# Layer 1's rotary halves: partition-swapping transfers in place of a second projection, and the queries' rotation on GpSimd

**Trace summary.** The page is one execution under the profiler, slowest core; times in us unless marked ns, Lnnn a source line. Parts: engine busy times, 40 slices in busy tenths (PEclk is TensorE's granted clock), DMA queues, the critical chain, the costliest instruction groups (busy, mean ns, idle before and its releaser), DMA issues.

```text
span 727.4 us, 14082 instructions
## 1 busy us (share of the span) xinstructions
PE 663.9 (91%) x5245; PEld 344.9 (47%) x5245; DVE 532.0 (73%) x949; ACT 404.9 (56%) x571; POOL 407.0 (56%) x597
## 2 busy tenths in 40 slices
PE   4489999999888998999999989999999998898997
PEld 3124343444223565766655633334334343365996
DVE  4778999998996593753554558899998988666454
ACT  2047777777775733333222247777777767744442
POOL 5543657676430164778754573756965734547544
PEclk9569999999997999999999999999999999999999
DMA  5829643552401454375653205348439460004311
GB/s 150 227 69 258 163 133 72 149 132 72 84 2 35 85 166 114 112 182 144 175 139 85 79 1 147 103 105 206 114 95 234 117 186 2 28 26 131 117 34 37
DMA packets 61943, 82.06 MB, mean 113 GB/s; under 512 B 6560, under 2 KB 46000, under 8 KB 59728
## 3 DMA queue, kind: packets, MB, share of 16 engines
q1 hardware_dynamic: 59840, 77.34, 40.9%
q0 software_dynamic: 1760, 3.62, 1.5%
q10 hardware_dynamic: 276, 0.21, 0.1%
HBM read 57.83 MB, written 25.80 MB: 115 GB/s over the span
## 4 chain that ended last, share of the span: by engine, by line
PE 67%; ACT 12%; DVE 12%; issue 4%; DMA 2%; POOL 2%; SPq 1%; DVEq 0%; ACTq 0%; POOLq 0%
PE pair L474 10%; ACT prob L877 10%; PE outs L596 7%; PE misc L487 6%; PE pair L348 6%; PE pair L442 5%; PE pair L350 5%; PE outs L487 5%; PE pair L349 5%; PE outs L380 3%; DVE negmax L1162 3%; PE misc L392 3%; PE outs L693 1%; PE misc L498 1%; PE pair L733 1%
## 5 line engine op out<-in xcount | busy, mean ns | idle before, releaser
L1162 DVE TENSOR_REDUCE negmax<-pair 128x2 f32<-128x1024 f32 x256 | 306.9, 1212 | 41.2 <-PE pair L442 39.5
L877 ACT ACTIVATE prob<-pair 128x1024 f32<-128x1024 f32 x256 | 260.9, 1024 | 99.4 <-PE pair L474 97.7
L474 PE MATMUL pair<-qstack,kstack 54*128 54x256 bf16 x1024 | 102.7, 279 | 23.7 <-ACT prob L877 23.4
L442 PE MATMUL pair<-kstack,qstack 51*128 51x512 bf16 (+1 forms) x512 | 102.6, 397 | 8.3 <-DVE negmax L1162 7.0
L1396 DVE TENSOR_TENSOR hid<-pair,silu 128x512 f32<-128x512 f32 x68 | 46.7, 688 | 74.8 <-PE pair L350 63.3
L474 PEld LDWEIGHTS pair<-qstack,kstack 54*128 54x128 bf16 x1024 | 30.1, 95 | 133.5 <-ACT prob L877 106.8
L1012 ACT ACTIVATE silu<-pair 128x512 f32<-128x512 f32 x68 | 40.6, 598 | 89.2 <-PE pair L350 89.0
L487 PE MATMUL outs<-prob,vaug 128*32 128x256 f32 x1024 | 86.2, 402 | 0.0
L487 PE MATMUL misc<-prob,vaug 128*32 128x256 f32 x1024 | 82.7, 398 | 1.5 <-DVE x L1190 1.3
L348 PE MATMUL pair<-xT,eh 128*128 128x512 f32 x136 | 71.8, 528 | 0.0
L596 PE MATMUL outs<-hid,down 128*128 128x512 f32 x136 | 69.5, 593 | 0.7 <-POOL hid L1811 0.7
(11 more groups left out here) (286 smaller groups left out, 1123.2 us busy)
## 6 DMA issues: line engine op xcount, KB each, us to landing
kstack<-k_terms SPq DMA_DIRECT2D x30, 384.0 KB
w_here<-w_rows SPq DMA_DIRECT2D x32, 256.0 KB, 4.8
w_there<-w_rows SPq DMA_DIRECT2D x32, 256.0 KB, 4.7
k_terms<-kparts SPq DMA_DIRECT2D x16, 384.0 KB, 2.6
qstack<-q_terms SPq DMA_DIRECT2D x30, 192.0 KB, 6.1
ctx_nat<-in_ctxT SPq DMA_DIRECT2D x16, 256.0 KB, 3.5
k_terms<-kparts SPq DMA_DIRECT2D x16, 256.0 KB, 3.0
w_nat<-in_L_gu SPq DMA_DIRECT2D x3, 1056.0 KB, 7.5
```

What stands on the lines that cost most here:

```text
L442: return nc.tensor.matmul(to, qstack[n % 3][rows, g, qt * P:(qt + 1) * P], kstack[n % 3][rows, g, :], start=True, stop=True)
L474: e = nc.tensor.matmul(bank[m + r][:, k * SQ:(k + 1) * SQ], kstack[n % 3][rows, g, (c + k) * P:(c + k + 1) * P], qstack[n % 3][rows, g, :] ...
L877: nc.scalar.activation(prob[:, quad % 2, 2 * g:2 * g + 2, c:c + 2, :].rearrange("p j c q -> p j (c q)"), pair[t_pair(n, step)][:, :, :], A ...
L1162: nc.vector.tensor_reduce(negmax[:, n % 2, 2 * g:2 * g + 2, qt], pair[score_pair(n, step)][:, :, :], AX.X, ALU.max, negate=True).then_inc( ...
```

**Starting point.**

- time, median of 3: 726.56 us (725.99 to 728.99)
- profiled execution: 728.74 us, span 727.4 us
- busy: TensorE / VectorE / ScalarE / GpSimd: 663.9 / 532.0 / 404.9 / 407.0 us
- share of the span: 91% / 73% / 56% / 56%
- chain that ended last: PE 67%, ACT 12%, DVE 12%, issue 4%, DMA 2%, POOL 2%
- mean granted clock of TensorE: 0.966
- hardware DMA queue q1: 77.34 MB, 40.9% of 16 engines

**Computes.**

```python
def _rotate_half(x):
    d = x.shape[-1] // 2
    return jnp.concatenate([-x[..., d:], x[..., :d]], axis=-1)
...
q = (query @ Wq.T + bq).reshape(B, Sq, H, Dh)
k = (key @ Wk.T + bk).reshape(B, Skv, H, Dh)
v = (value @ Wv.T + bv).reshape(B, Skv, H, Dh)
q = q * cq + _rotate_half(q) * sq_
k = k * ck + _rotate_half(k) * sk_
scores = jnp.einsum('bqhd,bkhd->bhqk', q, k) * scale
probs = jax.nn.softmax(scores, axis=-1)
ctx = jnp.einsum('bhqk,bkhd->bqhd', probs, v).reshape(B, Sq, H * Dh)
return ctx @ Wo.T + bo
```

**Patch.** Weights and biases with exchanged halves are gone (`wnat` holds 3 matrices in place of 5). Layer 1 projects once, as layer 0 does. Two transfers per batch copy the upper 64 partitions of the projected keys to the lower 64 of a second buffer and the lower to the upper; two more do so for the queries. ScalarE now copies layer 1's queries out of PSUM, and GpSimd does both products and the sum for the queries as for the keys. In the periods of both layers the four key projections stand at steps 11 to 14 (before: 12 to 15) and the turn of x at step 15 (before: 11). In the first FFN the projections, copies, rotations and transfers have other units. A helper `split_weights` joins two counters of weight splits and does the same work.

```diff
-def k_halves(n, which=0, half=1):
-    return 2 * (n if n < B else B + 2 * (n - B) + which) + half + 1
+def k_halves(n, half=1):
+    return 2 * n + half + 1
...  TensorE, k_project and q_project
-                e = nc.tensor.matmul(bank[m][:, keys], wnat[:, 1 + 2 * which, :], ctx_nat[:, n % 2, keys], start=True, stop=True)
+                e = nc.tensor.matmul(bank[m][:, keys], wnat[:, 1, :], ctx_nat[:, n % 2, keys], start=True, stop=True)
...
-                    if n < B:
-                        tok = slice(i * P, (i + 1) * P)
-                        e = nc.tensor.matmul(bank[m][:, tok], wnat[:, 0, :], xqT[:, tok], start=True, stop=True)
-                    else:
-                        e = nc.tensor.matmul(bank[m][:, i * SQ:(i + 1) * SQ], wnat[:, 2 * i, :], xqT[:, :], start=True, stop=True)
+                    tok = slice(i * P, (i + 1) * P)
+                    e = nc.tensor.matmul(bank[m][:, tok], wnat[:, 0, :], xqT[:, tok], start=True, stop=True)
...  TensorE, period
-                    if 0 <= b < B - 3 and step in (12, 13, 14, 15):
-                        k = step - 12
-                        if layer == 0:
-                            k_project(n + 3, m, 0, k, k + 1)
-                        else:
-                            k_project(n + 3, m, k // 2, 2 * (k % 2), 2 * (k % 2) + 2)
+                    if 0 <= b < B - 3 and step in (12, 13, 14):
+                        k_project(n + 3, m, step - 11, step - 10)
+                    if 0 <= b < B - 3 and step == 15:
+                        x_turn(n + 3, m)
...
                     if 0 <= b < B - 3 and step == 11:
-                        x_turn(n + 3, m)
+                        k_project(n + 3, m, 0, 1)
...  TensorE, ffn_0
-                    if m in (11, 12):
-                        k_project(B, M, m - 11)
+                    if m == 10:
+                        k_project(B, M)
...
-                    if m in (27, 28):
-                        k_project(B + 1, M, m - 27)
-                    if m in (46, 47):
-                        k_project(B + 2, M, m - 46)
+                    if m == 20:
+                        k_project(B + 1, M)
+                    if m == 46:
+                        k_project(B + 2, M)
...  ScalarE, ffn_0
-                    if m in (12, 13):
-                        copy_k(B, M, m - 12)
+                    if m == 11:
+                        copy_k(B, M)
...
-                    if m in (28, 29):
-                        copy_k(B + 1, M, m - 28)
+                    if m == 21:
+                        copy_k(B + 1, M)
+                    if m in (26, 32):
+                        copy_q(B + m // 32)
...  VectorE: rope_q and its calls are gone
-                for which in range(2):
-                    e = nc.vector.scalar_tensor_tensor(work[:, 2, which * SQ:(which + 1) * SQ], bank[m][:, which * SQ:(which + 1) * SQ],
-                                                       col[:, 2 * which:2 * which + 1], rope[:, which, 0:SQ], ALU.add, ALU.mult)
...  GpSimd
+            def rotate(part, whole, turned, table, roped, first, done):
+                if part < 2:
+                    at = (whole, turned)[part]
+                    nc.gpsimd.tensor_tensor(at, at, table[:, part, :], ALU.mult).then_inc(roped, 1)
+                else:
+                    pool.wait_ge(roped, 2 * first + 2)
+                    nc.gpsimd.tensor_tensor(whole, whole, turned, ALU.add).then_inc(done, 1)
             def rope_k(n, part):
                 pool.wait_ge(ld_w, 112)
+                pool.wait_ge(swapped_k, 32 * (n - B + 1))
+                rotate(part, work[:, 0, :], work[:, 1, :], rope, k_roped, n - B, k_turned)
+            def rope_q(n, part):
+                pool.wait_ge(swapped_q, 32 * (n - B + 1))
+                rotate(part, work[:, 2, 0:SQ], work[:, 2, SQ:2 * SQ], rope[:, :, 0:SQ], q_roped, n - B, q_turned)
...  DMA queue
+            def swap_k(n):
+                sp.wait_ge(k_copied, k_halves(n))
+                for r in range(2):
+                    nc.sync.dma_start(work[HALF * r:HALF * (r + 1), 1, :], work[HALF * (1 - r):HALF * (2 - r), 0, :]).then_inc(swapped_k, 16)
+            def swap_q(n):
+                sp.wait_ge(q_copied, n + 1)
+                for r in range(2):
+                    nc.sync.dma_start(work[HALF * r:HALF * (r + 1), 2, SQ:2 * SQ], work[HALF * (1 - r):HALF * (2 - r), 2, 0:SQ]).then_inc(swapped_q, 16)
...
             def period(layer, b):
                 n = B * layer + b
+                if layer and b < B - 2:
+                    swap_k(n + 2)
+                    swap_q(n + 2)
```

More of the change, by code:

```diff
@@ L174, in build @@
         warm = sbuf("warm", [P, 1], FP32)
-        wnat = sbuf("wnat", [P, 5, D], FP32)
-        col = sbuf("col", [P, 4], FP32)
+        wnat = sbuf("wnat", [P, 3, D], FP32)
+        col = sbuf("col", [P, 2], FP32)
         wo = sbuf("wo", [P, D], FP32)
@@ L308, in build @@
         x_normed_first, y_normed_last = sem("x_normed_first"), sem("y_normed_last")
+        swapped_k, swapped_q = sem("swapped_k"), sem("swapped_q")
         k_projected, k_copied, k_roped, k_turned = sem("k_projected"), sem("k_copied"), sem("k_roped"), sem("k_turned")
@@ L322, in build @@
         y_copied, y_high = sem("y_copied"), sem("y_high")
-        rt_hi, rt_lo, e_hi, e_low = sem("rt_hi"), sem("rt_lo"), sem("e_hi"), sem("e_low")
+        rt_hi, rt_lo, w_high, w_low = sem("rt_hi"), sem("rt_lo"), sem("w_high"), sem("w_low")
         logits_done, scored, routed, weights_set, w_turned, w_copied = (
@@ L329, in build @@
         sum_copied, sum_turned, sum_added = sem("sum_copied"), sem("sum_turned"), sem("sum_added")
-        gu_hi, gu_lo, gu_high, gu_low = sem("gu_hi"), sem("gu_lo"), sem("gu_high"), sem("gu_low")
+        gu_hi, gu_lo = sem("gu_hi"), sem("gu_lo")
         sg_done, su_done, ssilu_done, su_mul, sd_done = sem("sg_done"), sem("su_done"), sem("ssilu_done"), sem("su_mul"), sem("sd_done")
@@ L371, in bank_free, with k_project @@
                     pe.wait_ge(*left[n])
-            def k_project(n, m, which=0, first=0, last=4):
+            def k_project(n, m, first=0, last=4):
                 layer = n // B
@@ L379, in k_project @@
                 keys = slice(first * P, last * P)
-                e = nc.tensor.matmul(bank[m][:, keys], wnat[:, 1 + 2 * which, :], ctx_nat[:, n % 2, keys], start=True, stop=True)
+                e = nc.tensor.matmul(bank[m][:, keys], wnat[:, 1, :], ctx_nat[:, n % 2, keys], start=True, stop=True)
                 if last % 2 == 0:
                     e.then_inc(k_projected, last // 2 - first // 2)
-                    left[m] = k_copied, k_halves(n, which, last // 2 - 1)
+                    left[m] = k_copied, k_halves(n, last // 2 - 1)
             def v_project(n, m, first=0, last=KC):
@@ L391, in v_project @@
                     tok = slice(c * P, (c + 1) * P)
-                    e = nc.tensor.matmul(bank[m][:, tok], ctx_nat[:, n % 2, tok], wnat[:, 4, :], start=True, stop=True)
+                    e = nc.tensor.matmul(bank[m][:, tok], ctx_nat[:, n % 2, tok], wnat[:, 2, :], start=True, stop=True)
                 if last % 2 == 0:
@@ L421, in q_project @@
                 for i in parts:
-                    if n < B:
-                        tok = slice(i * P, (i + 1) * P)
-                        e = nc.tensor.matmul(bank[m][:, tok], wnat[:, 0, :], xqT[:, tok], start=True, stop=True)
-                    else:
-                        e = nc.tensor.matmul(bank[m][:, i * SQ:(i + 1) * SQ], wnat[:, 2 * i, :], xqT[:, :], start=True, stop=True)
+                    tok = slice(i * P, (i + 1) * P)
+                    e = nc.tensor.matmul(bank[m][:, tok], wnat[:, 0, :], xqT[:, tok], start=True, stop=True)
                 if i == 1:
                     e.then_inc(q_projected, 1)
-                    left[m] = (q_roped, n - B + 1) if n >= B else (q_copied, n + 1)
+                    left[m] = q_copied, n + 1
             def stacks_in(n, g):
@@ L608, in ffn_0 @@
             def ffn_0():
-                pe.wait_ge(e_low, EP + 1)
+                pe.wait_ge(w_low, EP + 1)
                 pe.wait_ge(ld_down, 16)
@@ L674, in shared_unit @@
                 xs = xT[:, 0, cols], xT[:, 1, cols]
-                pe.wait_ge(gu_low, 1)
+                pe.wait_ge(w_low, EP + 2)
                 pe.wait_ge(xT_lo, B + 2 * blk + 2)
@@ L798, in ffn_1 @@
                 finish_1(NB - 1)
-                pe.wait_ge(gu_low, len(GU_EARLY))
+                pe.wait_ge(w_low, EP + 1 + len(GU_EARLY))
                 pe.wait_ge(gu_lo, len(GU_LATE))
@@ L838, in scalar_program, with copy_k @@
             nc.scalar.activation(warm[:, :], rstd[:, 1, 0:1], ACT.Exp)
-            def copy_k(n, m, which=0, first=0, last=2):
-                act.wait_ge(k_projected, k_halves(n, which, last - 1))
+            def copy_k(n, m, first=0, last=2):
+                act.wait_ge(k_projected, k_halves(n, last - 1))
                 act.wait_ge(k_lo, n)
@@ L846, in copy_k @@
```

(109 more changed lines are left out.)

**Effect.** The kernel now needs 2.7% more time.

The changed kernel takes 746.09 us (median of 8 runs, 744.91 to 749.88) against 726.78 us for the kernel before in the same runs: the ratio is 1.027, with a 95% interval of 1.025 to 1.029. It is slower by 19 us.

A forecast was written before the change was run, and what follows sets the result against it. It took TensorE to set the pace in attention and bound the first FFN: 726.6 - 7.9 (five periods) - 0.4 (sixth) - 2.6 (first FFN) + 0.5 (swaps and GpSimd products) = 716.2 us, between 711.0 and 722.0.

The forecast's parts named there:

- TensorE's projections set the period: Layer 1's attention: single projections as in layer 0 save 1.6 us in each of five full periods, 7.9 us in all.
- I take their cost as hidden, perhaps 0.5 us in all: Added DMA swaps and two more 0.7 us GpSimd products a batch: hidden, as stacks are wanted only at next period's start.
- The strongest other way: Swap behind a 1 MB load holds GpSimd, stacks 3 us late in six periods, 734 us; slower by over 0.5%: 0.04.
- forecast 2.6 us shorter: First FFN: 2.4 us from key projections plus 0.9 from query projections, less 0.7 for a longer stall.
- The stall on the zero rows: First FFN: ScalarE's copy, one unit earlier, waits longer for the zero rows' transfers; 0.7 us charged.
- The key projections taken out: First FFN: three key projections go, 1.2 us each; the first gains nothing, leaving 2.4 us.

**Why the prediction was wrong.**

**The main cause.** The kernel became 19 us slower (746.1 against 726.8 us) because the change lengthened the path that prepares the next batches' stacks, and that path had 1 to 3 us of slack, by estimate, in a period of 26.4 us. A period cannot end before GpSimd has rotated and split keys and queries, the terms have gone through DRAM into the stacks, and the row maxima, queued behind them, have landed. The change put two waits for swaps and two more GpSimd products of 0.7 us on it. With both taken away the kernel took 727.0 us; with only the swaps taken away 735.2, with only the products 738.5. Part of the price was paid through the clock: TensorE's granted clock stood at its lower level (1.2 of 2.4 GHz) for 20.5 us of layer 1's attention against 3.4 us before, and with swaps and products taken away only the first stretch of it, 6.8 us, was left. The first period of layer 0, with the same work, took 24.5 us at full clock in the changed kernel and 26.6 with neither swaps nor products, where the clock stood at its lower level for 7 of them; at that price the extra time at the lower level is worth some 5 of the 10.3 us that layer 1's attention lost, an estimate.

**TensorE's projections set the period: right before the change, and not after it.** The prediction took 1.6 us from each of five periods because layer 0, with single projections, needs 24.8 us and layer 1 26.4. That is what single projections are worth: with neither swaps nor products the second to sixth periods took 24.8 to 25.4 us. With them they took 26.4 to 30.5, and the maxima went out 18.7 to 23.3 us into a period where they had gone out at 17.3 to 19.8. The size was too high even so: only three of the five full periods were as long as 26.4 us (the first two took 25.3 and 26.0), so that five periods of 24.8 would have saved 6.4 us and not 7.9. (From the two distances of 26.38 and 24.83 us the sum itself comes to 7.8.) With neither swaps nor products layer 1's attention was 5.0 us shorter than before.

**"I take their cost as hidden, perhaps 0.5 us in all": this is the step that failed.** It argued from a busy share, GpSimd at 56%, and from when the stacks are wanted. A busy share is no slack. The slack is in the order of the queue: maxima issued 17.7 us into the period, 5.8 to 7.9 us until the next could start, next period at 26.4. And even that is measured against the long period; against the 24.8 us that were to be gained the path before was already about as long as the whole period (23.5 to 25.6 us). So the gain of 1.6 us a period could be had only just, with nothing added: with neither swaps nor products TensorE still waited about 0.4 us for the maxima in three periods. The term of 0.5 us measured about 19 us.

**The strongest other way was right in part, and was priced too low.** The prediction named the swap queued behind a 1 MB load, with stacks 3 us late in six periods and 734 us at the end, and gave slower 4 in 100. The keys' swap did land 7.2 us after its issue behind such a load, and in 2.2 to 2.6 us where none stood ahead. But it was only a part: with the loads moved behind the swaps the kernel still took 745.2 us, as the load then stood ahead of other transfers of the same path, and the two products, which that case left out, were worth 7.6 us. The Trainium skill states, in "DMA: Bandwidth & Descriptors", section "Queues, rings and completion order", that on each DMA engine descriptors are consumed in ring order, and the semaphore's increment lands only after every earlier write of that engine. The trace agrees as far as the delay goes, 7.2 against 2.2 to 2.6 us.

**The first FFN: forecast 2.6 us shorter, measured 7.5 us longer.** Four things make up the difference:
- The stall on the zero rows was foreseen and came: ScalarE waited 6.4 us for the transfers where it had waited 4.5, TensorE 3.9 us where it had waited 2.1. The units behind it run 1.2 us later relative to the first, where the prediction charged 0.7.
- The key projections taken out did show: at unit 48, where the last of them had stood, the changed kernel gains 0.9 us at once (forecast 1.2).
- Between units 20 and 36 the changed kernel loses 1.5 us; with the swaps taken away it gains 1.1 us there, so this loss is the swaps'.
- The wait for the first batch's queries was missed. Their way now is copy, swap and three operations in place of VectorE's rotation from PSUM; their stack was issued at 345.3 us and not at 337.0, and TensorE stood still for 3.9 us at the first score, 5.7 us by the next two units. Neither the swap nor the products make this stall: with both taken away it is 5.8 us. With the queries rotated by VectorE again, in the old units, the FFN is 1.7 us longer than before and not 7.5. With the old amount of work but the new units it is 4.8 us longer, so most of this is the new order of the units, or ScalarE's copy of the queries, which came with it; no run tells the two apart.

**Which half did it.** With only the queries' half undone the kernel took 731.4 us: about 14.7 of the 19 us are the queries', 5.8 of them in the first FFN. Their second projection had cost TensorE two side jobs of 0.63 us in place of 0.42 a period and VectorE 0.9 us; taking it out bought 0.4 us a period and put 1.4 us of products on GpSimd plus a swap on the one path with no room. VectorE did both products with the bias in 0.47 us each; GpSimd takes 0.72 us for one without. The Trainium skill's "GPSIMD Engine Reference", section "Elementwise — side-by-side cycle accounting", has a two-input operation on GpSimd at about twice VectorE's time; here it is 1.5 times, between different forms.

**What stays open.** The first period of layer 1 took 26.6 us, 1.3 more than before, though its path is not late. TensorE's granted clock was at its lower level (1.2 of 2.4 GHz) there for most of these 7.5 us, 0.54 on average, after 9.5 us at full clock in which TensorE had been busy for 7.0:

```profile
441.50:449.00 7.50, 6.82 (x50) 2.27 (x52) 4.71 (x4) 3.95 (x5) 6.17 (x10) 0.54 0.11 31
```

(stretch in us, length, busy time and count of PE, PEld, DVE, ACT and POOL, granted clock, DMA share, GB/s). The same dip is in the profiles of all the other variants (26.3 to 26.7 us, with neither swaps nor products too) but one, the keys' half alone with the loads in place (24.5 us). It is some 1 to 2 us of the outcome, and no run isolated what brings it on.

**What to carry to other kernels.**

Before work is moved to an engine that is "half idle", follow what waits for it to its end: here the end was a small transfer queued behind larger ones, and its issue time and the time until what waits for it can start, against the start of the next period, gave the slack in one subtraction. Take that slack against the period that is hoped for, since a faster main engine uses it up. And a transfer that a period waits for must not stand behind bulk loads in the same queue; moving the load only helps if it then stands ahead of nothing on the same path (here the same move brought 1 us with both halves of the change in place and 5.6 us with the keys' half alone).

**What the runs showed of the hardware.**

A swap of partition halves of 2 x 128 KB from one buffer to another in on-chip memory landed in 7.2 us when a load of 1056 KB had been issued 1.5 us ahead of it in the same queue, and in 2.2 to 2.6 us with no load ahead. The two row-maxima transfers of 6 KB each, issued behind 1,152 KB of stacks, let the next period start only 5.8 to 7.9 us after their issue, where TensorE waited for them; the queries' stacks of 192 KB ahead of them took 6.5 us in the median. GpSimd's in-order queue passed the lateness of one operand on to work that did not need it: the splitting of the next maxima stood behind the queries' products, and TensorE waited 4.7 us for it in three places.
